# Storing operand parts in portions, and copying v ahead of the exponentials, in a four-block transformer kernel

### What does this kernel compute?

```python
# first dense attention
q = jax.nn.elu(q) + 1.0
k = jax.nn.elu(k) + 1.0
q = _apply_rope(q, sin, cos)
k = _apply_rope(k, sin, cos)
attn = jnp.einsum('bhnd,bhmd->bhnm', q, k) * scale
attn = jax.nn.softmax(attn, axis=-1)
attn_out = jnp.einsum('bhnm,bhmd->bhnd', attn, v)
...
# windowed layer, two of them
q = l2norm(q) * qs
k = l2norm(k) * ksc
q, k = rotary_xpos(q, k)
o = local_attention(q, k, v)          # windows of 64 queries on 128 keys, softmax
...
# second dense attention
qk = jnp.einsum('bhqd,bhkd->bhqk', q, k) / jnp.float32(np.sqrt(s))
p = jax.nn.softmax(qk, axis=-1)
p = p * jnp.triu(jnp.ones((s, s), dtype=p.dtype), k=0)
z = jnp.einsum('bhqk,bhkd->bhqd', p, v)
```

### What was edited?

The three part tensors move from the projection to the ring of operands, so that they live through the attention. The projection stores only the parts of the first unit and loads that unit. The attention stores the other three units of the first batch element ahead of loading unit 1, and the second batch element behind loading unit 2, and waits for each portion to land. In the windowed layers ScalarE's copy of v moves ahead of the four exponentials of the slot's even unit.

```diff
@@ class OperandRing
+        self.part = [ctx.enter_context(nc.sbuf_tensor(f"{tag}_{n}", [P, 2, TOK], BF16)) for n in ("hi", "mid", "lo")]
+        self.stored = sems(nc, f"{tag}_first_group_stored", f"{tag}_first_batch_stored", f"{tag}_second_batch_stored")
...
+    def store(self, sp, portion, level):
+
+        b, first, last = ((0, 0, 1), (0, 1, GROUPS), (1, 0, GROUPS))[portion]
+        at = slice(first * GROUP * HEAD_DIM, last * GROUP * HEAD_DIM)
+        for which in range(2):
+            for c in self.BLOCKS[which][level]:
+                sp.dma_start(self.parts[which, b, first:last, :, c].rearrange("g p d j t -> (g p) (d j) t"),
+                             self.part[level][at, which, b * SEQ:(b + 1) * SEQ]).then_inc(self.stored[portion], 16)
@@ project_heads
-        part = [sb(n, [P, 2, TOK], BF16) for n in ("hi", "mid", "lo")]
+        part = operands.part
...
-            for b, stored in enumerate((first_stored, second_stored)):
-                done = NU // BATCH * (b + 1)
-                for level, part_done in enumerate((hi_done, mid_done, lo_done)):
-                    sp.wait_ge(part_done, done)
-                    for which in range(2):
-                        for c in operands.BLOCKS[which][level]:
-                            sp.dma_start(k.parts[which, b, :, :, c].rearrange("g p d j t -> (g p) (d j) t"),
-                                         part[level][:, which, b * SEQ:(b + 1) * SEQ]).then_inc(stored, 16)
-                if b == 0:
-                    sp.wait_ge(first_stored, 16 * 2 * TERMS)
-                    operands.load(sp, 0)
-            sp.wait_ge(second_stored, 16 * 2 * TERMS)
+            for level, part_done in enumerate((hi_done, mid_done, lo_done)):
+                sp.wait_ge(part_done, NU // BATCH)
+                operands.store(sp, 0, level)
+            sp.wait_ge(operands.stored[0], 16 * 2 * TERMS)
+            operands.load(sp, 0)
@@ attention
+            for level in range(3):
+                operands.store(sp, 1, level)
+            sp.wait_ge(operands.stored[1], 16 * 2 * TERMS)
             operands.load(sp, 1)
             rows(0)
             operands.load(sp, 2)
+            for level in range(3):
+                operands.store(sp, 2, level)
+            sp.wait_ge(operands.stored[2], 16 * 2 * TERMS)
             for it in range(UNITS):
                 rows(2 * it + 1)
@@ window_layer, ScalarE
+                if LAG_V <= n < TILES + LAG_V:
+                    take_v(n - LAG_V)
                 if LAG_T <= n < TILES + LAG_T:
                     exp(2 * (n - LAG_T))
-                if LAG_V <= n < TILES + LAG_V:
-                    take_v(n - LAG_V)
                 if LAG_S <= n < TILES + LAG_S:
                     take_p(2 * (n - LAG_S))
```

More of the change, by code:

```diff
@@ L363, in project_heads @@
     (w_in, projected, drained, floored, exped, feature, swapped, swap_drained, cosined, sined, operand, hi_done,
-     rest1, mid_done, lo_done, first_stored, second_stored, v_ps, v_done, v_turned, v_tok_done, v_clean) = sems(nc, *(f"{tag}_{n}" for n in (
+     rest1, mid_done, lo_done, v_ps, v_done, v_turned, v_tok_done, v_clean) = sems(nc, *(f"{tag}_{n}" for n in (
         "weights_loaded", "projected", "projection_drained", "floored", "exp_done", "feature_ready", "pair_swapped",
         "swap_drained", "cos_done", "sin_done", "operand_ready", "hi_done", "rest1_done", "mid_done", "lo_done",
-        "first_parts_stored", "second_parts_stored", "v_projected", "v_ready", "v_turned", "v_tok_ready", "v_clean")))
+        "v_projected", "v_ready", "v_turned", "v_tok_ready", "v_clean")))
     NU = 2 * CHUNKS
```

### What does the profiler show before the change?

How to read it: one execution, slowest core, us unless ns; L and a number is a source line. 1 busy time by engine, 2 the same in 40 slices (tenths; PEclk the granted TensorE clock), 3 DMA queues, 4 the chain that set the end, 5 groups by cost and what they waited for, 6 DMA issues and landing times. The chain is left out here.

```text
span 1952.6 us, 29634 instructions
## 1 busy us (share of the span) xinstructions
PE 1605.0 (82%) x11120; PEld 874.2 (45%) x11120; DVE 1407.1 (72%) x2091; ACT 1129.6 (58%) x2178; POOL 604.3 (31%) x494
## 2 busy tenths in 40 slices
PE   6279999997578885888771999999965998989997
PEld 4012222223356653566540233333324776767775
DVE  3499999992766456664443999999925787869787
ACT  3228888885466733667341477777742554545454
POOL 2550000001566424564002122222211353535354
PEclk8659999998699986899885799999987898989899
DMA  2410001001011100111004001110011000000000
GB/s 69 145 34 18 18 18 28 7 1 47 28 23 29 26 19 23 29 29 26 1 5 163 17 18 21 24 36 5 4 28 49 1 1 0 0 0 0 0 0 21
DMA packets 56776, 49.14 MB, mean 25 GB/s; under 512 B 37800, under 2 KB 41256, under 8 KB 56016
## 3 DMA queue, kind: packets, MB, share of 16 engines
q1 hardware_dynamic: 56016, 45.29, 8.8%
q10 hardware_dynamic: 576, 2.16, 0.3%
q0 software_dynamic: 64, 0.07, 0.0%
HBM read 24.34 MB, written 14.68 MB: 20 GB/s over the span
## 5 line engine op out<-in xcount | busy, mean ns | idle before, releaser
L811 ACT ACTIVATE att_probs<-psum 128x512 f32<-128x512 f32 x1024 | 535.2, 602 | 214.4 <-PE psum L739 213.7
L822 DVE TENSOR_REDUCE att_neg_max<-psum 128x1 f32<-128x1024 f32 x512 | 600.8, 1219 | 77.2 <-PE psum L710 71.4
L710 PE MATMUL psum<-att_k_op,att_q_op 48*128 48x512 bf16 x1024 | 350.9, 409 | 89.2 <-PEq L370 67.7
L739 PE MATMUL psum<-att_q_op,att_k_op 50*128 50x512 bf16 x1024 | 314.0, 387 | 19.2 <-ACT att_probs L811 19.0
L1831 ACT ACTIVATE moe_hidden<-psum,moe_b 128x512 f32<-128x512 f32 x256 | 168.9, 690 | 136.6 <-PE psum L76 116.1
L757 PE MATMUL psum<-att_probs,att_v 128*32 128x512 f32 (+2 forms) x1664 | 203.1, 558 | 2.9 <-ACT att_sums L803 2.8
L739 PEld LDWEIGHTS psum<-att_q_op,att_k_op 50*128 50x128 bf16 x1024 | 78.2, 94 | 250.8 <-ACT att_probs L811 187.6
L64 DVE CAST moe_hidden_high<-moe_hidden 128x512 fp32r<-128x512 f32 x256 | 149.0, 599 | 41.7 <-ACT moe_hidden L1831 41.7
L1860 POOL TENSOR_TENSOR moe_hidden_low<-moe_hidden,moe_hidden_high 128x512 fp32r<-128x512 f32 x64 | 107.0, 1672 | 203.3 <-DVE moe_hidden_high L64 203.3
L710 PEld LDWEIGHTS psum<-att_k_op,att_q_op 48*128 48x128 bf16 x1024 | 72.6, 95 | 213.7 <-DVE att_neg_max L822 120.7
L898 POOL TENSOR_TENSOR att_diag<-att_probs,att_triangle 128x512 f32<-128x512 f32 x64 | 81.4, 1272 | 269.0 <-PE psum L760 176.7
(11 more groups left out here) (235 smaller groups left out, 2857.7 us busy)
## 6 DMA issues: line engine op xcount, KB each, us to landing
wl_v_shift<-wl_v SPq DMA_DIRECT2D x62, 128.0 KB, 2.3
att_q_op<-qk_parts SPq DMA_DIRECT2D x32, 192.0 KB, 3.2
att_k_op<-qk_parts SPq DMA_DIRECT2D x32, 192.0 KB, 4.2
qk_parts<-rot_hi SPq DMA_DIRECT2D x12, 256.0 KB
qk_parts<-plain_hi SPq DMA_DIRECT2D x12, 256.0 KB
qk_parts<-rot_mid SPq DMA_DIRECT2D x8, 256.0 KB
qk_parts<-plain_mid SPq DMA_DIRECT2D x8, 256.0 KB
moe_w<-in_moe_w SPq DMA_DIRECT2D x2, 1024.0 KB, 6.2
```

The costliest lines, as they stand in the source:

```text
L710: mm = pe.matmul(buf[:, half * CHUNK:(half + 1) * CHUNK], q_op[it % RING][at_rows(p, MAX_ROW), j, t * P:(t + 1) * P], k_op[it % RING][at_r ...
L739: pe.matmul(st_bank[e % 3], k_op[it % RING][at_rows(p, MAX_ROW + 2), j, t * P:(t + 1) * P], q_op[it % RING][at_rows(p, MAX_ROW + 2), j, ha ...
L811: act.activation(probs[:, g % PB, h, :], st_bank[e % 3], ACT.Exp, scale=scale).then_inc(exp_done, 1)
L822: dve.tensor_reduce(neg[:, t, p, j:j + 1], ring[e % 2], AX.X, ALU.max, negate=True).then_inc(ring_free, 1)
```

### How long did it take before?

| what | value |
|---|---|
| time, median of 3 runs | 1954.28 us (1953.3 to 1956.46) |
| the profiled execution: its time, its span | 1954.34 us, 1952.6 us |
| TensorE (PE) busy | 1605.0 us, 82% of the span |
| VectorE (DVE) busy | 1407.1 us, 72% |
| ScalarE (ACT) busy | 1129.6 us, 58% |
| GpSimd (POOL) busy | 604.3 us, 31% |
| mean granted TensorE clock | 0.901 |

### Did it help?

Faster: a run takes 2.9% less time than it did.

The changed kernel takes 1899.24 us (median of four runs, 1893.84 to 1902.14) where the kernel before takes 1955.37 us (four runs, 1953.3 to 1959.49). The ratio is 0.9707, 95% interval 0.9678 to 0.9736: faster by 56 us.

The account below looks back on a forecast made before the run. Two idle stretches were taken as the bound: the stores ending each projection and the windowed slots' wait for v's copy. The terms 20 + 23 - 1 + 24 = 66 us gave 1888 us, range 1873 to 1908 us.

Parts of the forecast that it names:

- the first term: Two attention starts: storing only a quarter of the first batch element starts them 20 and 23 us earlier, 43 us.
- The late maxima rows: Attention's first 50 us: the remaining stores share the queue with the maxima rows and nearly fit; 1 us charged.
- The windowed term: Windowed layers: v's copy fits ScalarE's idle time, saving TensorE nearly 1.35 us in about 18 slots, 24 us.
- The way to the slower side: Stores delay maxima rows by 43 us, v's copy delays exponentials 0.6 us in 32 slots, 19 us; near 1973 us; slower 0.03.

### Why the prediction came out near, and which step missed

The main cause of the 56 us by which the changed kernel is faster is that two waits left the path. First, the projections no longer end with stores that the first unit doesn't need: with the stores moved alone the kernel took 1922.1 us, 32.5 us less than the 1954.6 us of the kernel before beside it. Second, TensorE in the windowed layers no longer waits for v's copy behind the exponentials: with v's copy moved alone it took 1933.0 us, 21.6 us less. Together that is 54.1 us.

The forecast was 66 us (1888 us, range 1873 to 1908 us), with 43 us from the two attention starts, 24 us from the windowed layers, and 1 us lost to a late transfer of maxima rows. The measured 1899.2 us lies in the range, on its slower side.

The step that missed is the size of the first term. It held that with only a quarter of the first batch element stored, unit 0's parts would land near 73 us and its load near 79 us. The parts landed at 78.29 us and TensorE started at 84.49 us; 2.1 us of that come from a first store that was issued later in this execution (60.62 us instead of 58.53 us). Reckoned from the first store, the starts came 16.4 and 16.1 us sooner, 32.5 us instead of 43 us. A quarter of the bytes landed hardly sooner, because these stores kept only a quarter as many DMA engines busy: the share was 0.13 at 50 GB/s, against 0.53 at 204 GB/s for the transfers of a whole batch element. With the whole first batch element stored ahead of the load, in one run, the attentions started only 1.0 to 1.2 us later. With the same 64 KB transfers from the same 32 partitions, written to a buffer where their rows lie one behind the other, the share rose to 0.55, the load followed 1.3 us behind the last issue of a store, the attentions started 4.6 and 8.1 us sooner, and the kernel took 1887.7 us. So the shape of the destination, and not the bytes, sized this term. In the changed kernel the outermost dimension of the destination counts pairs of heads: 2 for one unit, 6 for three, 8 for a batch element, and the shares were 0.13, 0.39 to 0.40 and 0.53, which amounts to 2, 6 and 8 engines of 16. The source's partitions, 32, 96 and 128, stand in the same ratio; it is the buffer with its rows one behind the other that tells the two apart, with 0.55 from 32 partitions. The page "DMA: Bandwidth & Descriptors" of the Trainium skill states in its section "Why a DMA increments its semaphore by 16 and not by 1" that a transfer is spread over the largest number of engines, up to 16, that divides the slowest dimension (other than 1) of both sides. By that rule the numbers are 2, 6 and 8, and the trace agrees, with the shares 0.13, 0.39 to 0.40 and 0.53.

The late maxima rows were rightly judged small: the two later portions, stored inside the attention, held them up by 0.5 us.

The windowed term came out at its size, 24.3 us, but not as it was summed, and that its size was met is luck. It gave 18 slots of the two layers, a slot being one tile of 128 tokens, nearly 1.35 us each and nothing to the rest.

There were 12 full slots without a square root, six in each layer; their period fell from 9.66 us to 8.20, 8.87 and 8.50 us, 1.13 us on average and 13.6 us in all. A slot has an even and an odd unit of scores, and in one full slot of the first layer the way from the even unit's maxima to the next odd ones shrank from 5.16 to 3.76 us, while the way from the odd to the even ones grew from 4.50 to 4.77 us. There VectorE now waits for ScalarE's square of q more often. Over both layers that wait went from 14.2 us in 7 places to 22.3 us in 26.

The first three periods of each layer, while its pipeline fills, gained far more than full ones: 31.37 us fell to 23.60 us and 32.71 us to 22.05 us, 18.4 us. The slots with a square root gained 1.2 us in all. The passage into the drain, in which no new tile comes in, and the drain itself lost 3.1 us: the passage took 10.34 and 11.69 us instead of 9.79 us, and a slot of the drain 7.55 to 7.94 us instead of 7.50 us, where the forecast counted nothing. Between the first and last copies of v the layers gained 30.1 us (144.37 to 130.12 us, 146.22 to 130.33 us), and 5.8 us were lost ahead of, between and behind these stretches: 2.0, 2.0 and 1.8 us. The granted clock there was lower, 0.59, 0.77 and 0.88 instead of 0.72, 0.82 and 0.93, and TensorE's busy time longer by 3.6, 2.6 and 1.9 us; why the clock was lower is open.

The way to the slower side was that the exponentials would be held up by v's copy. In ten slots of each layer ScalarE still waited for the maxima once v was copied, for 0.29 to 0.97 us, so there they were not. In the four slots of the drain behind them they were: the even unit's exponentials began right behind the copy, 0.66 to 1.35 us after their maxima were ready, where it had been 0.03 us before. The drain's periods lost 0.7 us by all causes together; the 2.4 us of the passage lie ahead of the first exponentials that were held up, and what cost them is not shown.

### What carries over to other kernels?

When a stage ends with a transfer, ask which of its bytes the next stage needs first, and let the rest land during that stage if its queue has room. Before counting on a smaller transfer to land sooner, look at the share of the DMA engines: a slice that shortens the outermost dimension may lose engines as fast as it loses bytes, and the cure here was a layout of the destination, not fewer bytes. Count what reads the buffer too: the load of the first unit took 2.2 and 2.7 us longer from the new one. In an engine's fixed order, put a copy that frees a shared bank into the gap where that engine waits for another anyway.

### What did the runs show of the hardware that was not expected?

How many engines the stores kept busy followed the destination's outermost dimension: shares worth 2, 6 and 8 of 16, 23 to 26 GB/s each (50 GB/s over 2, 139 GB/s over 6, 204 GB/s over 8). With the rows of the same 32 partitions one behind the other in HBM, the rate rose from 50 to 143 GB/s.

The layer norm ahead of the second projection and the projection up to its first store became 1.9 us longer. From the windowed layers' addition to the first store of the second projection it took 38.0 us before and 37.9 us with the stores moved alone, but 39.9 us in the changed kernel and 39.7 us with v's copy moved alone. Windows of the changed kernel:

```profile
955.00:960.00 5.00, 5.00 (x31) 3.71 (x30) 1.35 (x5) 2.96 (x5) 0.00 (x0) 0.91 0.02 3
960.00:965.00 5.00, 4.18 (x27) 3.99 (x27) 2.20 (x5) 2.38 (x5) 0.00 (x0) 0.78 0.00 0
965.00:970.00 5.00, 2.85 (x14) 2.56 (x12) 1.49 (x2) 1.45 (x2) 0.34 (x1) 0.50 0.00 0
```

The same work in the kernel before:

```profile
995.00:1000.00 5.00, 5.00 (x37) 4.18 (x35) 1.86 (x6) 2.96 (x5) 0.00 (x0) 1.00 0.01 3
1000.00:1005.00 5.00, 4.12 (x33) 3.70 (x32) 2.29 (x5) 2.51 (x6) 0.00 (x0) 1.00 0.00 0
```

The granted clock falls to 0.50, 1.2 GHz, inside the layer norm, where the kernel before held 1.00, 2.4 GHz, from 995 to 1005 us with TensorE as busy (5.00 and 4.12 us of 5). The instructions of this stretch are the same, and the loss came with the reordering in an earlier stage and not with the stores; why the clock falls there is left open. It takes back 1.9 us of the second attention's earlier start; with 0.6 us more behind the first maximum (413.4 us to the addition, 412.8 us before) that is why this stage gained 13.6 us and not 16.1 us. With the stores moved alone the stage gained 18.7 us: the stretch ahead of the stores kept its length, and the attention behind its first maximum took 410.7 us. Why that last part is 2.7 us shorter than in the changed kernel is not shown.
